# Six layers as one run of attention units, with each group's feed-forward laid among the units of the next group

**Trace summary.** The page is one execution under the profiler, slowest core; times in us unless marked ns, Lnnn a source line. Parts: engine busy times, 40 slices in busy tenths (PEclk is TensorE's granted clock), DMA queues, the critical chain, the costliest instruction groups (busy, mean ns, idle before and its releaser), DMA issues.

```text
span 2328.8 us, 90880 instructions
## 1 busy us (share of the span) xinstructions
PE 1971.4 (85%) x35138; PEld 1567.2 (67%) x35138; DVE 1581.5 (68%) x3036; ACT 1328.0 (57%) x3174; POOL 1137.6 (49%) x1094
## 2 busy tenths in 40 slices
PE   5699996499976899966999769997689996799974
PEld 3588885377754677755777557776567774577753
DVE  4544445678855788765788657886578875578856
ACT  1255554477743677635777446775367772477741
POOL 1111112566633666626666346664266662466632
PEclk7799998699978999988999989998899997799987
DMA  4000000222211222203222122332032320223210
GB/s 144 3 7 4 4 5 0 62 70 71 71 49 32 71 70 70 72 10 81 67 69 70 38 56 69 71 71 58 7 90 70 71 70 16 68 69 71 69 48 21
DMA packets 169605, 124.50 MB, mean 53 GB/s; under 512 B 56169, under 2 KB 166182, under 8 KB 169254
## 3 DMA queue, kind: packets, MB, share of 16 engines
q1 hardware_dynamic: 169510, 123.05, 21.1%
HBM read 25.38 MB, written 1.05 MB: 11 GB/s over the span
## 4 chain that ended last, share of the span: by engine, by line
PE 52%; issue 27%; ACT 8%; POOL 7%; DVE 1%; POOLq 0%; ACTq 0%; DVEq 0%
PE psum L1637 8%; PE psum L1620 6%; PE psum L1596 5%; PE psum L1549 4%; PE psum L1551 4%; PE psum L1550 4%; PE psum L1574 4%; ACT qkT L1220 3%; PE psum L1628 3%; PE psum L1607 2%; PE psum L1498 2%; PE psum L1505 2%; ACT sq L1215 2%; POOL wl L637 2%; POOL ra L657 2%
## 5 line engine op out<-in xcount | busy, mean ns | idle before, releaser
L657 POOL TENSOR_TENSOR ra<-rt 128x512 f32<-128x512 f32 x384 | 492.5, 1283 | 380.1 <-DVE rt L934 380.1
L934 DVE TENSOR_TENSOR rt<-psum,rot_tab 128x1024 f32<-128x1024 f32 x384 | 468.5, 1220 | 264.1 <-ACT sq L1215 263.8
L665 POOL TENSOR_TENSOR qks<-ra,rn 128x512 f32<-128x512 f32 x384 | 392.4, 1043 | 72.9 <-ACT rn L1256 72.9
L1549 PE MATMUL psum<-wh,xTh 128*128 128x512 f32 x576 | 282.2, 490 | 12.9 <-DVE rt L934 6.5
L1226 ACT ACTIVATE oT<-psum 128x512 f32<-128x512 f32 x192 | 114.8, 598 | 275.0 <-PE psum L1628 275.0
L939 DVE TENSOR_REDUCE ssq<-sq 128x8 f32<-128x512 f32 x384 | 259.6, 676 | 0.0
L1215 ACT ACTIVATE sq<-psum 128x512 f32<-128x512 f32 x384 | 229.6, 598 | 31.9 <-PE psum L1551 16.5
L1574 PE MATMUL psum<-ident,qks 128*128 128x128 f32 x1536 | 240.4, 279 | 8.5 <-POOL qks L665 8.5
L1220 ACT ACTIVATE qkT<-psum 128x512 f32<-128x512 f32 x384 | 230.9, 601 | 13.6 <-PE psum L1574 13.2
L1637 PE MATMUL psum<-wo,oT 128*128 128x128 f32 x1536 | 231.6, 296 | 4.1 <-ACT oT L1226 4.1
L1551 PE MATMUL psum<-wh,xTl 128*128 128x512 f32 x576 | 234.1, 406 | 0.0
(11 more groups left out here) (156 smaller groups left out, 3818.2 us busy)
## 6 DMA issues: line engine op xcount, KB each, us to landing
vw<-v SPq DMA_DIRECT2D x1152, 65.0 KB, 2.0
vw<-v SPq DMA_DIRECT2D x384, 32.5 KB, 1.8
wst<-in_L_ffn_Wqkv SPq DMA_DIRECT2D x28, 256.0 KB, 3.4
wst<-in_L_ffn_Wqkv SPq DMA_DIRECT2D x7, 512.0 KB, 5.7
wo<-in_L_ffn_Wo SPq DMA_DIRECT2D x7, 512.0 KB, 3.9
xin<-x SPq DMA_DIRECT2D x108, 32.0 KB
xin<-x SPq DMA_DIRECT2D x108, 31.8 KB
w1st<-in_L_ffn_W SPq DMA_DIRECT2D x7, 341.0 KB, 4.0
```

Of the source, the lines that this page charges most:

```text
L657: pool.tensor_tensor(halves(ra[:, ab, :]), halves(rt[:, ab, 0, :]), halves(rt[:, ab, 1, :])[:, :, ::-1, :], ALU.add).then_inc(add_done, 1)
L665: pool.tensor_tensor(qks[:, ab, :].rearrange("p (g d) -> p g d", d=DH), ra[:, ab, :].rearrange("p (g d) -> p g d", d=DH), rn[:, ab, :].uns ...
L934: dve.tensor_tensor(rt[:, ab, :, :], qk_bank.unsqueeze(1).to_broadcast([P, 2, HW]), rot_tab[:, :, :, :, :].rearrange("p c a h d -> p c (a ...
L1549: pe.matmul(ps, xh, whi, start=True, stop=False)
```

**Starting point.**

| what | value |
|---|---|
| time, median of 3 runs | 2331.21 us (2318.84 to 2333.13) |
| profiled execution | 2330.82 us, span 2328.8 us |
| TensorE matmul busy | 1971.4 us (85%), 35138 matmuls |
| TensorE weight load busy | 1567.2 us (67%) |
| VectorE busy | 1581.5 us (68%) |
| ScalarE busy | 1328.0 us (57%) |
| GpSimd busy | 1137.6 us (49%) |
| chain that ended last | TensorE 52%, issue 27%, ScalarE 8%, GpSimd 7% |

**Reference program.**

```python
x = post_layer_norm_2(...)                    # first two stages
for l in range(6):
    h = shift_tokens(x)                       # features 64..127 moved by one token
    q, k, v = split(h @ Wqkv[l])              # 16 heads of 64
    q, k = rotary(l2norm(q) * qs[l]), rotary_inv(l2norm(k) * ks[l])
    o = local_attention(q, k, v, window=32)   # this window and the one before it
    x = x + o @ Wo[l]                         # 1024 -> 128
    h = shift_tokens(x)
    a, gate = split(layer_norm(h) @ W1[l] + b1[l])     # 128 -> 2 x 341
    x = x + (a * gelu(gate)) @ W2[l] + b2[l]           # 341 -> 128
return layer_norm(x + kept)
```

**Change tried.** The loop over layers is unrolled, and all units count through. Each layer is eight unrolled units (group 0) and a loop of three turns of eight units (groups 1 to 3); the pipeline is not drained between layers. The feed-forward of group g of a layer is put into steps 3 to 7 of the eight units that follow that group; that of a layer's last group goes into the first units of the next layer. The shift for it comes by DMA in place of a matmul, the bias b2 is one more row of W2, and the first Gelu tables are fetched inside the run, two loads a group. The q/k/v weight parts, the rotary tables and Wo get two slots, and the next layer's weights are split during the units. The feed-forward's accumulators share the PSUM banks of the units (`FA`, `FG`, `YF`), which adds waits.

```diff
-UPER = 2 * HALVES
+UPER = G * HALVES
+class Ff:
+    def __init__(self, l, g):
+        back = isinstance(g, int) and g == 0
+        self.n = g + l * GROUPS
+        self.layer = l - 1 if back else l
+        self.batch = B - G if back else g * G - G
+def stream(eng, body):
+    for l in range(LAYERS):
+        for k in range(UPER):
+            body(l, 0, k, lambda lag: l > 0 or k - lag >= 0, l > 0)
+        with eng.Fori(1, GROUPS) as g:
+            for k in range(UPER):
+                body(l, g, k, lambda lag: True, True)
     for k in range(UPER):
-        body(0, k, lambda lag: k - lag >= 0)
...
+        body(LAYERS, 0, k, lambda lag: k - lag < 0, True)
...
-        wh = sb("wh", [P, QUARTERS, 3 * QW], F32R)
+        wh = sb("wh", [P, 2, QUARTERS, 3 * QW], F32R)
-        rot_tab = sb("rot_tab", [P, 2, 2, HQ, DH])
+        rot_tab = sb("rot_tab", [P, 2, 2, 2, HQ, DH])
+        FA, FG = (bank[0], bank[3], bank[5]), (bank[1], bank[4], bank[6])
+        YF = TB_[:, D:3 * D]
```

TensorE, the steps that carry the feed-forward (`ffn` is true but for the first group of the first layer):

```diff
+            def body(l, g, k, live, ffn):
+                ...
+                    if ffn and k == 6:
+                        pe.wait_ge(f_h, ff.n * FB + (1 - FB))
+                    project_qka(at)
+                if live(1):
+                    if ffn and k == 6:
+                        pe.wait_ge(f_h, ff.n * FB + (2 - FB))
+                    mask3(Unit(l, g, k - 1))
+                    ...
+                    if ffn and k == 5:
+                        pe.wait_ge(f_xT, ff.n)
+                    project_qkb(at)
+                ...
+                if ffn and k >= 6:
+                    ...
+                    mm = down(ff, k - 6)
+                ...
+                    project_wo(old)
+                if ffn and k == 4:
+                    transpose_xf(ff, at if live(0) else None)
+                if ffn and k == 5:
+                    ...
+                    pe.wait_ge(f_split, ff.n)
+                    if live(0):
+                        pe.wait_ge(u_v, nu(at))
+                        pe.wait_ge(u_rotb, nu(at))
+                    hidden(ff, 0)
+                    if live(1):
+                        pe.wait_ge(u_sub, nu(Unit(l, g, k - 1)))
+                    hidden(ff, 1)
+                    if live(2):
+                        pe.wait_ge(u_o, nu(Unit(l, g, k - 2)))
+                    hidden(ff, 2)
```

ScalarE, VectorE and GpSimd, what is added to their steps:

```diff
+                    # ScalarE
+                    if k == 6 and ffn:
+                        act.preload_act_table_set("natural_log_exp_and_others")
+                    inverse_norm(at)
+                if k == 2 and l + 1 < LAYERS:
+                    split_wq(l + 1, g)
+                if k == 4 and ffn:
+                    take_xfT(Ff(l, g))
+                if k == 5 and ffn:
+                    if live(1):
+                        exps3(Unit(l, g, k - 1))
+                    act.preload_act_table(ACT.Gelu)
+                    for j in range(FB):
+                        gelu(Ff(l, g), j)
+                    # VectorE
+                if k == 4 and ffn:
+                    norm_apply(Ff(l, g).n + LN_FF, zg, ng)
+                ...
+                if k == 3 and ffn:
+                    ff_stats(Ff(l, g))
+                if k == 5 and ffn:
+                    for j in range(FB):
+                        gated(Ff(l, g), j)
+                    # GpSimd
+                if k == 5 and ffn:
+                    split_xf(Ff(l, g))
+                ...
+                if k == 2 and l + 1 < LAYERS:
+                    split_wq(l + 1, g)
+                if k == 3 and ffn:
+                    rsqrt_of(Ff(l, g).n + LN_FF)
+                if first and k == 4 and l + 1 < LAYERS:
+                    table(l + 1)
```

More of the change, by code:

```diff
@@ L96, with __init__ @@
 class Unit:
-    def __init__(self, i, k):
-        self.u = i * UPER + k
+    def __init__(self, l, g, k):
+        back = isinstance(g, int) and g == 0 and k < 0
+        self.u = g * UPER + (l * UNITS + k)
         self.half = k % HALVES
-        self.batch = i * 2 + k // HALVES
+        self.beta = g * G + (l * B + k // HALVES)
+        self.batch = B + k // HALVES if back else g * G + k // HALVES
         self.bpair = (k // HALVES) % 2
-        self.vwn = i * 2 + k // 2
-def unit_steps(eng, body, tail, between=None):
-    for k in range(UPER):
-        body(0, k, lambda lag: k - lag >= 0)
[L110 to L116, removed]
+        self.layer = l - 1 if back else l
[3 more added lines that the diff above has]
+        self.n = g + l * GROUPS
+        self.layer = l - 1 if back else l
+        self.batch = B - G if back else g * G - G
[6 more added lines that the diff above has]
+                body(l, g, k, lambda lag: True, True)
+    for k in range(UPER):
+        body(LAYERS, 0, k, lambda lag: k - lag < 0, True)
 def build(nc, t, out):
@@ L153, in build @@
         wst = sb("wst", [P, QUARTERS, 3 * QW])
-        wh = sb("wh", [P, QUARTERS, 3 * QW], F32R)
[L155 to L158, removed]
+        wst_t = wst[:, :, :].rearrange("p q n -> p (q n)").rearrange("p (s n) -> p s n", n=HW)
+        wo = sb("wo", [P, 2, INNER // P, D])
         xTh = sb("xTh", [P, 2, P], F32R)
@@ new lines, in windows @@
+            def windows(at):
+                sp.wait_ge(u_v, nu(at))
+                sp.sem_inc(sp_go, 1)
+                sp.wait_ge(u_o_ps, nu(at, 2))
+                for e in range(2):
+                    for w in range(WINDOWS):
+                        skip = WINDOW if w == 0 else 0
+                        r0 = e * 2 * WINDOW
+                        sp.dma_start(vw[r0 + skip:r0 + 2 * WINDOW, at.half, w, :, :],
+                                     v3[WINDOW * (w - 1) + skip:WINDOW * (w + 1), at.half, e, :, :]
+                                     ).then_inc(ld_vw[at.half], 16)
@@ new lines, in body @@
+            def body(l, g, k, ffn):
+                at = Unit(l, g, k)
+                first = isinstance(g, int) and g == 0
+                last = isinstance(g, int) and g == GROUPS - 1
+                if first and k == 0 and l + 1 < LAYERS:
+                    sp.wait_ge(wq_split, (l + 1) * QUARTERS)
+                    load_wq(l + 1)
+                if k == 3 and ffn:
+                    sp.wait_ge(u_y, nu(Unit(l, g, -1)))
+                    sp.sem_inc(sp_go, 1)
+                    load_z(Ff(l, g))
+                if l == LAYERS:
+                    return
+                if first and k == 4 and l + 1 < LAYERS:
+                    if l > 0:
+                        sp.wait_ge(u_y, nu(Unit(l, g, -1)))
+                    load_wo(l + 1)
+                windows(at)
+                if at.half == 1 and not (last and l == LAYERS - 1 and k >= G):
+                    sp.wait_ge(x3_ps, nx(at, 2))
+                    sp.sem_inc(sp_go, 1)
+                    sp.wait_ge(f_x, (g + l * GROUPS) * 2 + GROUPS)
+                    sp.sem_inc(sp_go, 1)
+                    b = (g + 1) % GROUPS * G if isinstance(g, int) else g * G + G
+                    load_x(b + k // HALVES, at.bpair)
+                if first and k == UPER - 1:
+                    if l + 1 < LAYERS:
+                        sp.wait_ge(w1_split, l + 1)
+                        load_w1(l + 1)
+                    if l > 0:
+                        sp.wait_ge(u_y, nu(Unit(l, g, 4)))
+                        load_w2(l)
@@ L555, in _ @@
+            for b in range(2):
+                load_x(b, b)
+            for b in range(2):
+                sp.wait_ge(x3_ps, b + 1)
+                load_x(b + 2, b)
+            for l in range(LAYERS):
+                for k in range(UPER):
+                    body(l, 0, k, l > 0)
+                with sp.Fori(1, GROUPS - 1) as g:
                     for k in range(UPER):
-                        body(i, k, True)
+                        body(l, g, k, True)
                 for k in range(UPER):
-                    body(OUTER - 1, k, False)
@@ L687, in _, with xT_low, table @@
+            def xT_low(slot, count):
+                pool.wait_ge(x3_hi, count)
+                pool.tensor_tensor(xTl[:, slot, :], xTf[:, slot, :], xTh[:, slot, :].bitcast(F32),
+                                   ALU.subtract).then_inc(x3_done, 1)
+            def table(l):
+                sc = qks_all[:, l, :, :]
                 for c in range(2):
-                    ins = pool.tensor_tensor(rot_tab[:, c, :, :, :],
+                    ins = pool.tensor_tensor(rot_tab[:, l % 2, c, :, :, :],
@@ L711, in _ @@
-                add_b2(GROUPS - 1)
-                split_wq(l + 1, GROUPS - 2)
-                split_wq(l + 1, GROUPS - 1)
+            def body(l, g, k, live, ffn):
+                first = isinstance(g, int)
+                if k == 5 and ffn:
+                    split_xf(Ff(l, g))
+                if live(0):
+                    at = Unit(l, g, k)
+                    add(at, 0, u_rota, u_sca, u_adda)
+                    add(at, 1, u_rotb, u_scb, u_addb)
+                    scale(at, 0, u_adda, u_ta_ps, u_sca)
```

(268 more changed lines are left out.)

669 lines of the change are left out of this document (170 added, 499 removed).

**Forecast.** TensorE was taken to bound the units; layers of 278 instead of 313 us save 213 us over six, and about 30 us stay exposed at the end: 2331 - 213 + 30 = 2148 us. Predicted 2150 us, 8 in 10 between 2080 and 2230.

**Effect.** New time over old: 1.040, so slower.

| | before | after |
|---|---|---|
| time, median | 2332.17 us (4 runs) | 2424.99 us (2415.0 to 2434.99, 4 runs) |
| ratio to before, 95% interval | | 1.040 [1.033, 1.047] |
| profiled execution, span | 2330.82, 2328.8 us | 2424.3, 2422.1 us |
| TensorE matmul busy, matmuls | 1971.4 us, 35138 | 1981.7 us, 35080 |
| VectorE, ScalarE, GpSimd busy | 1581.5, 1328.0, 1137.6 us | 1532.3, 1367.8, 1127.9 us |

The kernel became 4% slower. The work is the same but for the shift of the feed-forward, which is a transfer now; what has to be found is why the layers, now without drain and refill, are not shorter.

What follows compares the result with a forecast made beforehand.

Steps and rivals of the forecast that it cites:

- TensorE bounds the units at 7.08 us each, and the feed-forward of a group adds about 7.5 us there: Steady units: TensorE busy 27.93 of 28.32 us; feed-forward: eighteen matmuls 4.4 us, with transposes about 7.5 us a group.
- 86 us of each layer are drain, feed-forward and refill, and most of it can be won: Layer of about 313 us less 226.6 us of units leaves 86 us; the change was to save 35 us a layer.
- the 278 us forecast: One layer after the change: 226.6 us units, 30 feed-forward, 12 new stalls, 9 first-run code; 35 us less than 313.
- Code that runs for the first time stalls TensorE, so unrolled code costs 9 us a layer: Unrolled code, sixteen units a layer: first runs stall TensorE by about 1.75 us each; 9 us a layer allowed.
- way to the other side: Each group stalls units 12 us, eight-unit loop stalls for code every turn: layer 323 us, end about 2420; slower: 0.04.
- 3 us of new stalls a group, from table loads and shared PSUM banks: Feed-forward among the units: table loads and waits for shared PSUM banks add 3 us a group, 12 a layer.
- the 226.6 + 30 us: TensorE's work in a layer: thirty-two units 226.6 us, plus feed-forward matmuls and transposes 30 us.
- All matmuls at full clock: Feed-forward matmuls priced at full clock: down projection 2.7 us, twelve hidden 2.9; before, that stage ran at 0.80.

**Why the prediction was wrong.**

The main cause of the measured outcome is the length of TensorE's unit loop. Written with eight units a turn it is fetched anew on every turn: instruction fetches of 16 KB went from 83 to 289, TensorE's waits for code from 30 to 176 us. With TensorE's loop in turns of four units and all else as changed, the fetches were 105, the waits 63 us, and the kernel took 2284.3 us in place of 2424.99; and the kernel before, with nothing but this loop lengthened to eight units, went from 2335.08 to 2581.24 us. The second cause is the load that replaced the shift matmul: ten microseconds at every group, because its 127-partition half moves at 70 packets a us, where the 128-partition half moves at over 800. With this load left out, and the token shift of the feed-forward with it, the changed kernel took 2306.48 us in place of 2424.99. With that half cut into 112 and 15 partitions and the four-unit loop, all work done, the kernel took 2159.01 us, 0.923 [0.920, 0.927] of the kernel before.

Point by point:

- *TensorE bounds the units at 7.08 us each, and the feed-forward of a group adds about 7.5 us there.* Right. With both causes cured, eight units and their feed-forward take 65.8 us, against 64.1 by this sum, with TensorE busy for 63.6.
- *86 us of each layer are drain, feed-forward and refill, and most of it can be won.* Right: with both cured a layer is 277.9 us, against the 278 us forecast and 313 before, though the forecast's 278 holds 21 us for stalls that turned out to be others than it named (waits for code are then 66 us in the run, 11 a layer). In the kernel as changed it was won and then given back inside the layer.
- *Code that runs for the first time stalls TensorE, so unrolled code costs 9 us a layer.* This step failed; it is the term that was most too small. It counted the sixteen units that stand in the program and took the loop's later turns as free, as those of the four-unit loop had been; but all thirty-two units of a layer were fetched. The waits were 176 / 6 = 29 us a layer. The forecast gave 9 us a layer more for this only in its way to the other side, and even that was too little.
- *3 us of new stalls a group, from table loads and shared PSUM banks.* This term failed too: it was too small, and wrong in what it counted. The load of the shifted x had no price in the sum. TensorE stood 85.4 us behind it and 20.5 us for the layer norm behind it, 4.4 us a group; and with the four-unit loop, cutting up the load alone won 125 us of time (2284.3 to 2159.01), 5.2 us a group. Table loads and shared banks were not tried one by one, but no large wait is left for them: with neither the load nor the eight-unit loop, TensorE's largest wait that has to do with the feed-forward is 25.8 us in the whole run, for the layer norm. With the waits as measured, 29 us a layer for code and 4 x 4.4 for the rest, the sum comes to 303 us; of the 16 us still missing to 319.7, some 11 are busy time of TensorE above the 226.6 + 30 us that were summed for it (267.3 us).
- *All matmuls at full clock.* Not so in the kernel as changed, where a layer's mean granted clock was 0.94. The stops also slow the matmuls behind them: a layer has TensorE busy for 267.3 us as changed and for 259.2 us with both causes cured, 8 us of the 42 us between the two layers. The other 34 are idle time.
- *The strongest way to the other side, about 2420 us.* The time is nearly the measured one, and half of its mechanism was (code on every turn). That the sum came so near is partly luck: it put 18 us a layer on code and 12 us a group on stalls of the units behind the hidden features, where 29 and 4.4 were measured, the latter behind a load that it did not name. It was given 4 in 100. The trace of the kernel before could have spoken for more: a loop of four units has 657 matmuls with as many weight loads, some 1,300 instructions, and nothing in the trace showed a longer one being kept.

The Trainium skill, page "Runtime: NRT & Kernel Launch", section "Instruction fetch mechanics", says that instructions come in blocks of 16 KiB and that TensorE's instruction memory holds 2048 instructions. The traces agree: 16.4 KB a packet, a loop of some 1,300 matmuls and weight loads kept and one of some 2,600 not. It also says that a taken branch to code outside a window of two blocks has to wait for a fetch. At the head of the eight-unit loop in the kernel before there are 12 such waits of 4.4 us, one for each time it turned back; but two blocks are 512 instructions, and the loop of some 1,300 turned without any fetch, so that the window is wider here. The same section calls the cost of going on from block to block mostly hidden; here the measurement differs: of the 176 us only some 25 stand where the loop turns back, and the rest in the middle of the code, most of it in runs of short matmuls.

The page "DMA: Bandwidth & Descriptors" of the Trainium skill, section "Why a DMA increments its semaphore by 16 and not by 1", says that a transfer is spread over the largest number of engines up to 16 that divides the slowest dimension of both its sides, and that 127 partitions go to one. The trace agrees: 70 packets a us for that half against over 800 for the 128-partition half, and 7.6 us of waiting in place of 126.6 once it was cut into 112 and 15.

What stays open: in the kernel with the four-unit loop and the load cut up, TensorE still waits 66 us on issue. With the four-unit loop alone it is 63 us, and only some 2 of them fall into the stretches, over 190 us of each layer, in which the loop turns without fetches; so it goes with the code that is still fetched, such as the unrolled first group of each layer. What it would save to shorten that code was not tried.

**What to carry to other kernels.**

When a loop's body grows, count the instructions of its busiest engine before counting its work: the trace shows which loop lengths were kept (no fetches while it turns) and a longer one may have to be priced as code that is fetched on every turn, the more so where that engine runs many short instructions. When a matmul on the bounding engine is traded for a transfer that an in-order engine waits for, price the transfer from issue to use, by its shape, and see what stands behind that engine. A loss that is made of two separate waits needs an experiment for each and one for both; here 119 + 141 us for each alone against 275 us for both showed that neither loss had stood in for the other, and with both cured the time came to what had been forecast.

**What the runs showed of the hardware that was not expected.**

- TensorE's waits for code fall mostly on runs of short instructions: 60 of the 100 waits on issue after the change stand in the scores, 64 matmuls with as many weight loads in under 1 us.
- Turning back in a loop that is not kept cost 4.4 us a time in the kernel before with its loop lengthened (52.9 us, 12 times), and 2.1 us a time in the changed kernel (25.3 us, 12 times).
- Branching forward over the down projection inside a kept loop showed as waits of 0.16 to 0.21 us (2.0 us in 12 waits).
- One transfer of 127 partitions by four pieces of 256 bytes took about 9 us from issue to use; as 112 and 15 partitions it was nearly always there in time.
- After a stop of 4.7 us TensorE's granted clock was 0.50 and matmuls took 0.79 us in place of 0.48, on top of the stop itself.
